# A graph network's relation stage: each block of nodes closed inside the gather stream, its results passed through DRAM

### Which function is being tuned?

```python
# relation layer: 64 edge types, 8 basis matrices
a = w_comp[etypes]
z = x[src]
msg = a[:, 0:1] * (z @ weight[0])
for b in range(1, num_bases):
    msg = msg + a[:, b:b + 1] * (z @ weight[b])
msg = msg * norm
agg = jax.ops.segment_sum(msg, dst, num_segments=num_nodes)
out = relu(agg + h_bias + x @ loop_weight)
x = layernorm(x + out)               # residual, normalization
# attention layer, its projections
q, k, v, s = x @ Wq + bq, x @ Wk + bk, x @ Wv + bv, x @ Ws + bs
```

### What was edited?

Each block is closed at a slot of its own, `fin[n]`: the one that begins 8 tiles or more behind the block's even share of the edges, or the end of the stream. A check on the sorted targets sends the kernel to its general path where a block's edges come later. The closing is spread over seven slots. Its buffers hold one block (`XO`, `yb`, `z`, `rows`); old rows are read from DRAM for each block, and queries, skip rows and new `X` go to `rest_table` in DRAM, from which the attention stage reads them at its start. The normalization uses `bn_stats` and `bn_aggr`. Products and projections write a second half of the banks of `psW`. The edge types of even and odd groups lie in the two halves of the partitions, so that types are matched up to two groups ahead.

```diff
+LAG = 8
+        rest_table = nc.dram_tensor("table_rest", [NP, 3 * D], F32).ap()
 # attention_pass, sync / tensor / scalar
+            if not gat:
+                sp.dma_start(Q[:], g["rest_table"][:, 0:D].rearrange("(b p) f -> p b f", p=BN)).then_inc(S["queries_in"], 16)
...
+            if not gat:
+                pe.wait_ge(S["queries_in"], 16)
             with pe.Fori(0, g["n_pairs"](pe)) as i:
...
+            for k, x in enumerate(() if gat else (g["SKIP"], g["X"])):
+                act.dma_start(x[:], g["rest_table"][:, (k + 1) * D:(k + 2) * D].rearrange("(b p) f -> p b f", p=BN)).then_inc(S["rest_in"], 16)
 # relation_tiles
+    fin = [min(NSL, slot_behind(min(NT, -(-(E * (n + 1)) // (NB * 128)) + LAG))) for n in range(NB)]
+    END = NSL + 7
...
 # sync
+            for k in range(1, END):
...
+                for m in range(NB):
+                    if fin[m] - 5 == k:
+                        if m >= 1:
+                            sp.wait_ge(S["var_ready"], m)
+                        sp.dma_start(XO, table[m * BN:(m + 1) * BN]).then_inc(S["old_in"], 16)
+                    if fin[m] + 3 == k:
+                        sp.wait_ge(S["x_ready"], m + 1)
+                        sp.dma_start(rest_table[m * BN:(m + 1) * BN, 2 * D:3 * D], z).then_inc(S["new_stored"], 16)
+                    if fin[m] + 6 == k:
+                        sp.wait_ge(S["used"], 2 * m + 2)
+                        sp.dma_start(table2[m * BN:(m + 1) * BN], rows[:, 0:2 * D]).then_inc(S["rows_out"], 16)
+                        sp.dma_start(rest_table[m * BN:(m + 1) * BN, 0:2 * D], rows[:, 2 * D:4 * D]).then_inc(S["rows_out"], 16)
...
 # tensor
+            def finish(k):
+                for n in range(NB):
+                    if fin[n] == k:
+                        turn_old(n)
+                    if fin[n] + 1 == k:
+                        layer_rows(n, k)
+                    if fin[n] + 3 == k:
+                        turn_new(n)
+                    if fin[n] + 4 == k:
+                        projections(n, 0, k)
+                    if fin[n] + 5 == k:
+                        projections(n, 1, k)
...
                     if k >= 2:
                         pe.wait_ge(S["added"], k - 1)
+                    finish(k)
                     for i, t in enumerate(tiles):
...
-            for b in range(NB + 5):
-                if b + 1 < NB:
-                    turn_old(b + 1)
-                if b < NB:
-                    layer_rows(b)
...
+            for k in range(NSL, END):
+                finish(k)
 # scalar, match_types
-                if q >= 1:
-                    act.wait_ge(S["coef_made"], q)
+                if q >= 2:
+                    act.wait_ge(S["coef_made"], q - 1)
 # vector
                     dve.wait_ge(S["summed"], k + 1)
+                    take_finished(k)
                     V.tensor_tensor(to, to, psW[:, k % 2, 0:WIN * NBAS].rearrange("p (b w) -> p b w", b=NBAS), ALU.add).then_inc(S["added"], 1)
                     dr()
-            dve.wait_ge(S["x_in"], 16)
...
+                    norm(k)
+            for k in range(NSL, END):
+                take_finished(k)
+                norm(k)
```

More of the change, by code:

```diff
@@ L149, in build @@
                  deg=deg, more_i=more_i, counts=counts, wide_i=wide_i, planes=planes, planes_i=planes_i,
-                 is_wide=is_wide, X128=X128, RES128=RES128, Q128=Q128, SKIP128=SKIP128, rows_table=tab[128])
+                 is_wide=is_wide, X128=X128, RES128=RES128, Q128=Q128, SKIP128=SKIP128, rows_table=tab[128], rest_table=rest_table)
         attention_pass(g, "e0", tab[132], 132, 4, True)
@@ L664, in _ @@
                                       xo[:, u, :]).then_inc(row_stored[u], 16)
+            if not gat:
+                act.wait_ge(S["rest_in"], 32)
             if gat:
@@ L1360, in relation_tiles @@
     nc, a, iota, eye, deg, counts, planes, steps_i = (g[k] for k in ("nc", "a", "iota", "eye", "deg", "counts", "planes", "steps_i"))
-    X, RES, more_i, wide_i = (g[k] for k in ("X", "RES", "more_i", "wide_i"))
+    more_i, wide_i, rest_table = (g[k] for k in ("more_i", "wide_i", "rest_table"))
     NBAS = 8
@@ L1374, in relation_tiles, with slot_behind, first_tile @@
     turn_slot = [max(2, slot_of[2 * NCHUNK * j] - 4) for j in range(NJ)]
+    def slot_behind(tile):
+        q, t = divmod(tile, GT)
+        return q * NBT + sum(1 for b in TB if b[0] < t)
+    def first_tile(slot):
+        return slot // NBT * GT + TB[slot % NBT][0]
+    fin = [min(NSL, slot_behind(min(NT, -(-(E * (n + 1)) // (NB * 128)) + LAG))) for n in range(NB)]
+    END = NSL + 7
     with ExitStack() as ctx:
@@ L1394, in relation_tiles @@
         loopw = sb("loopw", [D, D])
-        xT = sb("xT", [D, 2, BN])
+        xT = sb("xT", [D, BN])
+        xn = sb("xn", [D, BN])
         L = sb("L", [128, 2, CB, BN], F16)
-        wc = sb("wc", [64, NBAS])
-        rest = sb("rest", [64, NBAS])
-        wcp = sb("wcp", [64, 3, NBAS], BF16)
+        wc = sb("wc", [128, NBAS])
+        rest = sb("rest", [128, NBAS])
+        wcp = sb("wcp", [128, 3, NBAS], BF16)
         one = sb("one", [128, 3])
-        off = sb("off", [64, 2])
-        typ = room(g["Q128"], 0, 64, 2 * GT * 128, I32).rearrange("p (u e) -> p u e", u=2)
+        off = sb("off", [128, 2])
+        half = [slice(64 * u, 64 * u + 64) for u in range(2)]
+        typ = room(g["Q128"], 0, 128, GT * 128, I32)
+        at = GT * 128
+        XO, yb, z = (room(g["Q128"], at + k * D, BN, D) for k in range(3))
+        at += 3 * D
+        rows = room(g["Q128"], at, BN, 4 * D)
+        at += 4 * D
+        stats, mean_var = room(g["Q128"], at, BN, 6), room(g["Q128"], at + 6, BN, 2)
+        late = room(g["Q128"], at + 8, 1, 2 * NB).rearrange("p (k n) -> p k n", k=2)
+        at += 8 + 2 * NB
+        assert at <= NB * D
         at = 0
-        tyo = room(g["SKIP128"], at, 64, GT * 64, BF16)
+        tyo = room(g["SKIP128"], at, 128, GT * 64, BF16)
         at += GT * 64
@@ L1439, in relation_tiles @@
         real = room(g["RES128"], 1024, 128, NT)
[L1442 to L1448, removed]
         qw = sb("qw", [D, 4 * D])
@@ L1456, in relation_tiles @@
         psI = ctx.enter_context(nc.psum_tensor(name + "psI", [128, 512], F32))
-        psR, psX = psW, psC
+        psX, psY = psT[:, 256:256 + BN], psT[:, 384:384 + BN]
+        psR = psW[0:BN, :, 256:256 + D]
+        psP = psW[0:BN, :, 256:512]
         iol, ioh = psI[:, 0:BN], psI[:, BN:BN + 2 * NB]
-        S = {n: sem(n) for n in ("idx_in", "consts", "weights_split", "types_far", "types_ready", "coef_made", "products_ready", "summed", "added", "x_turned",
-                                 "x_copied", "rows_done", "rows_used", "widest", "widest_turned", "ready", "totalled", "cum_ready", "started",
+        S = {n: sem(n) for n in ("idx_in", "consts", "weights_split", "types_far", "types_ready", "coef_made", "products_ready", "summed", "added", "old_in", "x_turned",
+                                 "x_copied", "rows_done", "rows_used", "new_stored", "rows_out", "widest", "widest_turned", "ready", "totalled", "cum_ready", "started",
                                  "paired", "starts_known", "tabled", "slots_turned", "tables_out", "blocks_ready", "places_ready",
-                                 "counted", "copied", "narrowed", "plane_stored", "x_in", "zero_set", "zeroed", "weights_in", "var_ready", "rooted", "x_ready", "new_turned",
+                                 "counted", "copied", "narrowed", "plane_stored", "zero_set", "zeroed", "weights_in", "var_ready", "rooted", "x_ready", "new_turned",
                                  "new_copied", "made", "used")}
@@ L1467, in relation_tiles @@
         stored = [sem(f"stored{u}") for u in range(2)]
-        rows_stored = [sem(f"rows_stored{u}") for u in range(2)]
         block = ctx.enter_context(nc.Block())
@@ L1473, in load_types @@
             def load_types(q):
-                sp.dma_start(typ[:, q % 2, :], a["type_p"][q * (GT * 128):(q + 1) * (GT * 128)].partition_broadcast(64)).then_inc(types_in[q % 2], 16)
+                sp.dma_start(typ[half[q % 2]], a["type_p"][q * (GT * 128):(q + 1) * (GT * 128)].partition_broadcast(64)).then_inc(types_in[q % 2], 16)
             sp.dma_start(idx[:], a["src_cols"]).then_inc(S["idx_in"], 16)
             for to, of in ((dst[:, 0:NT], a["dst_cols"]), (first[:], a["dst_cols"][0, :].partition_broadcast(128)),
-                           (wgt[:, 0:NT], a["weight_cols"]), (wc[:], a["L1_gnn_w_comp"]),
+                           (wgt[:, 0:NT], a["weight_cols"]), (wc[half[0]], a["L1_gnn_w_comp"]), (wc[half[1]], a["L1_gnn_w_comp"]),
                            (bases[:], a["L1_gnn_weight"].rearrange("b i o -> i b o")), (loopw[:], a["L1_gnn_loop_weight"])):
@@ L1487, in _ @@
             n = 0
-            for q in range(1, NGR + 2):
-                if q + 1 < NGR:
+            for k in range(1, END):
+                q, b = divmod(k, NBT)
+                if b == 0 and q + 1 < NGR:
```

(203 more changed lines are left out.)

8 lines of the change are left out of this document (2 added, 6 removed).

### Where does the old version spend its time?

One profiled execution on the slowest core, in us unless ns is written; L12 is line 12 of the kernel. 1 busy time (PEld: TensorE's weight loads), 2 busy tenths in 40 slices (PEclk: granted clock), 3 DMA queues, 4 the chain that ended last, 5 costly groups with the idle time before them and its releaser, 6 DMA issues. The chain is left out here.

```text
span 4294.1 us, 62945 instructions
## 1 busy us (share of the span) xinstructions
PE 2848.7 (66%) x19910; PEld 2532.7 (59%) x19911; DVE 2983.0 (69%) x7075; ACT 1293.9 (30%) x1568; POOL 2652.6 (62%) x2665
## 2 busy tenths in 40 slices
PE   3676667766746656566667466666666657997688
PEld 2566656665635555565556355565555547887566
DVE  4767776777666666666665577777777777996545
ACT  2323232323234444444441223222222313443100
POOL 3777777777537777777771477777777732564000
PEclk7666666665666677777779677777777778998799
DMA  3222222222234555445451233333333314551453
GB/s 73 60 62 62 59 61 61 60 58 58 50 76 118 141 141 141 135 136 138 136 156 51 80 105 104 104 105 104 105 104 104 105 56 95 119 116 46 115 183 88
DMA packets 163300, 415.61 MB, mean 97 GB/s; under 512 B 61299, under 2 KB 88271, under 8 KB 156840
## 3 DMA queue, kind: packets, MB, share of 16 engines
q0 software_dynamic: 95296, 224.30, 18.9%
q1 hardware_dynamic: 64404, 187.52, 16.6%
q10 hardware_dynamic: 3432, 1.61, 0.1%
HBM read 345.77 MB, written 67.48 MB: 96 GB/s over the span
## 5 line engine op out<-in xcount | busy, mean ns | idle before, releaser
L558 POOL DMA_INDIRECT e21G<-table,e21src x858 | 824.7, 961 | 386.4 <-issue 254.6
L558 POOL DMA_INDIRECT e0G<-table,e0src x858 | 822.2, 958 | 323.5 <-issue 250.5
L1533 POOL DMA_INDIRECT t1G<-table,t1idx x806 | 762.9, 947 | 324.9 <-issue 242.0
L1608 PE MATMUL t1psW<-t1CO,t1G 128*128 128x192 f32 x1612 | 442.6, 439 | 212.0 <-issue 189.6
L1608 PEld LDWEIGHTS t1psW<-t1CO,t1G 128*128 128x128 f32 x1612 | 378.3, 263 | 218.4 <-issue 193.5
L591 PE MATMUL e0psQ<-Q,e0OT 121*128 x1716 | 309.7, 319 | 39.6 <-issue 35.1
L591 PEld LDWEIGHTS e0psQ<-Q,e0OT 121*128 121x128 f32 x1716 | 307.6, 284 | 45.1 <-issue 45.1
L598 PE MATMUL e21psQ<-Q,e21OT 121*128 x1716 | 242.9, 289 | 98.3 <-DVE e21G L843 58.8
L2287 POOL TENSOR_TENSOR e22Z<-e22Z,e22C 121x847 f32<-121x847 f32 (+1 forms) x104 | 200.2, 1956 | 163.0 <-ACT e22Z L2278 163.0
L1859 DVE TENSOR_TENSOR t1AT<-t1AT,t1psW 128x192 f32 x186 | 65.1, 350 | 339.1 <-PE t1psW L1608 338.5
L598 PEld LDWEIGHTS e21psQ<-Q,e21OT 121*128 121x128 f32 x1716 | 208.8, 194 | 133.1 <-DVE e21G L843 87.9
(11 more groups left out here) (453 smaller groups left out, 6055.7 us busy)
## 6 DMA issues: line engine op xcount, KB each, us to landing
e22C<-counts SPq DMA_DIRECT2D x26, 1487.0 KB
llC<-planes SPq DMA_DIRECT2D x52, 743.5 KB
Q<-in_type_p SPq DMA_DIRECT2D x62, 416.0 KB
counts<-X SPq DMA_DIRECT2D x13, 1487.0 KB
planes<-SKIP SPq DMA_DIRECT2D x26, 743.5 KB
counts<-RES SPq DMA_DIRECT2D x13, 1487.0 KB
e0G<-table,e0src POOLq DMA_INDIRECT x858
e21G<-table,e21src POOLq DMA_INDIRECT x858
```

Source lines behind the costliest of these rows:

```text
L558: nc.gpsimd.indirect_dma_start(out=G[:, u, t, 0:width], out_offset=None, in_=table, in_offset=bass.IndirectOffsetOnAxis(ap=src[:, u, t:t + ...
L1533: nc.gpsimd.indirect_dma_start(out=G[:, q % 2, t, :], out_offset=None, in_=table, in_offset=bass.IndirectOffsetOnAxis(ap=idx[:, q * GT + t ...
L1608: mmi = nc.tensor.matmul(psW[:, k % 2, 0:WIN * NBAS], G[:, q % 2, t, :], CO[:, k % 2, i].rearrange("p b w -> p (b w)"), start=(i == 0), st ...
```

### How long did it take before?

| what | value |
|---|---|
| time, median of 3 runs | 4305.94 us (4305.89 to 4306.03) |
| the profiled execution's own time | 4295.86 us |
| its span | 4294.1 us |
| TensorE, VectorE, ScalarE, GpSimd busy | 2848.7, 2983.0, 1293.9, 2652.6 us |
| gathers of the relation stage (line 1533) | 806, busy 762.9 us, idle ahead of them 324.9 us |

### What was expected?

The prediction took GpSimd's gathers to set the pace where the change acts. From 4306 us it took off 90 for closings leaving the tail and added 5 for stalls and reading back: 4221 us, between 4205 and 4250.

### Did it help?

The edit cost 0.73% of the run time.

| | before | with the change |
|---|---|---|
| median (lowest to highest) | 4305.98 us (4305.89 to 4307.12) | 4334.94 us (4329.97 to 4340.33) |
| span of the profiled execution | 4294.1 us | 4337.9 us |

The ratio is 1.0073, 95% interval 1.0057 to 1.0089: slower by some 29 us, where 85 us less had been forecast. The runs with the change also differ more among one another.

The account below looks back on a forecast made before the run.

Parts of the forecast that it names:

- gathers set the pace: Where the change acts: 806 GpSimd row gathers one behind the other, 0.94 us plus 0.30 us of issue each.
- 25 of 26 closings leave the tail: Hole behind the stage's last gather: 25 of the 26 block closings move under the gathers, saving about 90 us.
- The block left over: Behind the last addition: one block is still closed there with nothing to overlap it, estimated at 10 to 12 us.
- the step of 17 us to the next gather stays: Between the last projection taken and the attention stage's first gather: 17 us, unchanged.
- reading Q, SKIP and X back costs 2 us: Start of the attention stage: Q, SKIP and X are read back under its gathers, 2 us added.
- the closings' work fits under the gathers: Gather stream: TensorE and VectorE go from 62% and 65% busy to some 73%; TensorE pays perhaps 4.3 us per block.
- stalls between the engines cost 3 us: Gather stream with the closings in it: 3 us added for engines stalling on one another.
- The way to the other side: In-order TensorE, VectorE and ScalarE halt until gathers lack buffers: 5 us per block, 130 us, 4346 us; slower 0.03.

### Why was the prediction wrong?

The prediction was 4221 us (4205 to 4250), by saving the tail and paying little for it in the stream. The measured time is 4334.9 us. The main cause is the transfer of the edge types: SyncE, held up by the closings' waits, issues it too late to make up for the 2.2 MB of stores (a block's neighbour counts, in two transfers called counts and planes) that stand right ahead of it in the same queue. So TensorE waits 325 us for the matched types that ScalarE makes of them instead of 113, the gathers run out of buffers for 126 us instead of 3, and the gather stream grows from 1040.6 to 1154.0 us. With the type loads alone issued one group earlier the changed kernel took 4222.9 us, 0.9808 of the kernel before.

- **That gathers set the pace, 0.94 us and 0.30 us of issue each.** That is how it was before, and how it is again with the early loads (3.4 us of waits for TensorE). In the changed kernel it stopped being so: GpSimd waited 125.8 us for TensorE.
- **That 25 of 26 closings leave the tail, saving some 90 us.** From the last addition to the last projection taken there were 101.0 us, now 13.1. The block left over costs 13.1 us, not 10 to 12, as it waits 3.3 us for the store of the block ahead; with the early loads it costs 9.9. The hole between the stages shrank by 73.9 us, and by 85.2 with the early loads, because the last addition now comes 21.2 us (13.4) behind the last gather, not 8.3 as was assumed.
- **That the step of 17 us to the next gather stays, and that reading Q, SKIP and X back costs 2 us.** Measured: 18.1 us for the step, and from the attention stage's first gather to the end 3.2 us more than before (1895.9 against 1892.7); how much of that is the reading back is not shown.
- **That the closings' work fits under the gathers, 73% busy.** With the early loads TensorE and VectorE were busy 70% of the same 200 us of the stream, and GpSimd lost nothing. TensorE paid 3.4 us a block (17.2 us more in 200 us, a block every 40), estimated were 4.3.
- **That stalls between the engines cost 3 us. This step failed.** In place of the 3 us GpSimd waited 125.8 us for TensorE instead of 3.4, and the gather stream grew by 113.4. The step looked at TensorE, VectorE and ScalarE, whose shares it had, and left out SyncE, which has no busy time in the page but one program in which a wait holds up all that stands behind it (it issued nothing from 2198.4 to 2230.3 us, waiting for a block's new rows). The change put waits for a closing's variance, rows and projections into that program, 904.5 us in all, and let the stores of a block's counts go out in any slot instead of once a group behind the type load. In the median a type load was then issued 15.9 us ahead of the match that needs it instead of 28.0. That would often have been enough for one that lands in about 6 us, as with the stores put back behind the load (4241.2 us, at 12.6 us ahead). It was not enough for the 16 that had counts and planes right ahead of them and took 15.5 to 19.5 us. Before the change 25 of 59 loads had such stores right ahead too, but at least 20.3 us until their match, and none was waited for. Asking for the closings' data two slots later, which halved those waits, gave only 4287.7 us. Why a block's stores cost just that much is not measured further; what is shown is that the load's landing goes from about 6 to about 17 us behind them.

The way to the other side that the prediction named, engines halting one another until the gathers run out of buffers, at 4346 us, is close to what happened in size, and it had been given a chance of 0.03. But it had 5 us for each of 26 closings, from engines that wait on one another; that the size is close is luck. The trace has few long stalls, at type loads (11 of TensorE's 56 waits for types were longer than 9 us, the longest 17.1), and moving ScalarE's matching ahead of its closing steps gave 4308.5 us, no more than 26 us of the loss; together with the early loads it gave nothing (4223.8).

In the longest stall, in which TensorE stood still for 17.1 us and GpSimd for 13.7, the types were issued at 2232.2 us, 0.4 behind the planes. Of their 64 packets 20 ran between 2234.6 and 2236.4 us. The other 44 began only at 2242.8, while the packets of the planes ran (2238.6 to 2247.9), and the last of them ended at 2249.3, 1.3 us behind the last of the planes. On each of the 16 DMA engines the descriptors of one ring are consumed in the order in which they were put there, says the Trainium skill (DMA: Bandwidth & Descriptors, section "Queues, rings and completion order"). By that rule the part of a load that shares a ring with stores issued ahead of it starts behind them; the trace agrees for those 44 packets.

### What carries over to other kernels?

When work moves under a stream, go through the program of the engine that only issues transfers as well: for each transfer the stream lives on, ask which waits now stand ahead of it and how many bytes lie ahead of it in its queue. A small load with a deadline belongs ahead of the large stores that have none, and one buffer turn earlier if the buffer is free. A bounding engine's wait that was near zero before is the line to look at first: it went from 3.4 to 125.8 us here, and from there the chain goes back in three steps, over TensorE's wait for matched types and ScalarE's for their transfer to the issuing engine's own waits.

### What did the runs show of the hardware?

The same nine products of a closing (18 matrix instructions) took 4.2 us from the first start to the last end for block 24, at a granted clock of 0.50 (1.2 GHz), and 2.2 us for block 25, at 1.00 (2.4 GHz), 17 us later; ahead of the first, TensorE had waited 1.1 us for a copy. Busy times in these two stretches of the changed kernel (behind a stretch and its length stand busy us and instructions of TensorE, its weight loads, VectorE, ScalarE and GpSimd, then TensorE's granted clock, the DMA share and GB/s):

```profile
2395.20:2399.10 3.90, 3.90 (x18) 3.90 (x19) 0.69 (x1) 0.00 (x0) 0.00 (x0) 0.50 0.02 4
2412.60:2414.70 2.10, 2.10 (x18) 1.97 (x18) 0.00 (x0) 0.00 (x0) 0.00 (x0) 1.00 0.60 219
```

And a transfer's latency was a matter of its neighbours: where ScalarE waited for the 416 KB of types, they came 5.7 us behind their issue (median) without stores right ahead, and 15.5 to 19.5 us behind it with them. The price of stores ahead was there before the change as well: for 13 of the loads right behind a store, whose packets can be told apart in the trace of the kernel before, the last packet ended 11.6 to 15.8 us behind the issue; it was hidden, as their matches came at least 20.3 us behind it. In the longest stall of the changed kernel counts, planes and types, 2.71 MB of packets together, took 18.8 us from the first issue to the match, which is 144 GB/s, beside the gathers.
